# A recurrent convolution on two interleaved chains: planned readings, shared-out normalising and another order of VectorE's work

## Chip, core and metric

The kernel runs on one core of one Trainium2 chip. The metric is the device time of one execution in microseconds (us), as the median of several runs. Beside it there is one profiled execution, whose trace is read below. In the trace PE is TensorE, DVE is VectorE, ACT is ScalarE, POOL is GpSimd and SP is SyncE.

## What is computed

The input `x` is 64 images of 128 channels, 36 rows and 100 columns. It is first normalised by groups of four channels over whole images (`_gn`). Then the rows of an image are gone through from top to bottom: the output of one row is added to the next row before it is convolved along its width with nine taps. The result is added to `x`.

```python
w = jnp.transpose(kernel[:, :, 0, :], (2, 0, 1))
def conv_row(row):
    return jax.lax.conv_general_dilated(row, w, window_strides=(1,), padding=[(PAD, PAD)],
                                        dimension_numbers=('NCH', 'OIH', 'NCH'))
def step(carry, x_row):
    inp = x_row + carry
    out = jax.nn.relu(conv_row(inp) + bias[None, :, None])
    return (out, out)
_, outs = jax.lax.scan(step, jnp.zeros_like(x_rows[0]), x_rows)   # over the 36 rows
# with x normalised over groups of 4 channels x 36 x 100:  result = x + outs
```

## The kernel before

The 64 images are two chains of 32, and each chain goes through four groups of eight images, 36 rows each: 144 rows, one behind the other. Channels lie on the 128 partitions. The loop over `step` does one row of each of two "lanes". Chain 1 lags chain 0 by `LEAD` = 23 steps, so there are 167 steps in three stages. In steps 0 to 22 both lanes work on chain 0, four images each ("half steps"); in steps 23 to 143 lane 0 does chain 0 and lane 1 chain 1, eight images each; in steps 144 to 166 both lanes do halves of chain 1.

The nine taps are done as a fast convolution with three outputs at a time. For each lane and step:

- VectorE forms the input row: `input_row` (L714) adds the positive part of the last row's result in PSUM to the normalised row `xn` and writes `z`. `middle_streams` (L724, L726, L730) makes `e`, a difference in `z`, and `middle` from it. `last_difference` (L737) and `end_streams` (L744) make the last difference and `ends`.
- TensorE (`middle_products`) multiplies `e`, then the two halves of `middle`, into `y_ps`, `one_ps` and `minus_ps`: three times six instructions a lane, lane 0 and then lane 1. Then `end_products` adds both `ends` to `y_ps`, twelve instructions a lane. All are issued by L375. A bank is not written again before it was read: the first product of a row waits until `positive_part` has read that lane's plane 0.
- ScalarE (`take_one`, L493) brings `one_ps` and the bias to `plus_one`.
- VectorE takes sums and differences of `plus_one` and `minus_ps` (`outer_outputs`, L685 to L692) into `part` and `y_ps`; `inner_outputs` (L700) does the last plane and waits for the operation of `outer_outputs` just before it. `end_products` waits for `outer_outputs` and for `ends`.
- ScalarE (`positive_part`, L506 and L509) writes the positive part once the next row's `z` is done. GpSimd (`final`, L365) adds it to `x`. Its addition for lane 0 waits for lane 1's next `middle`, that for lane 1 for lane 1's next `ends`. SyncE stores three rows at a time.

ScalarE has two more tasks. It normalises three rows ahead (a "chunk"): `normalise` (L481) takes two instructions an image, and in the three steps of a chunk images 0 to 2, 3 to 5 and 6 to 7 of the next chunk are done (`NORM_AT`). The last of them releases the `z` of that chain's next chunk. And it reads the next group's images once for their statistics, half an image at a time: `take_sum` (L529) and `take_square_sum` (L538), with a small `minus_base` (L524) at an image's first half. The 16 halves of a group are taken in the group's rows 13 to 28, one half a row (`TAKES`); rows 29 to 32 turn them into scale and shift. Chain 1 does the same 23 steps later, so in three steps of every 36 both chains take a half in one step.

What orders the work is each engine's program order and its semaphores. On ScalarE a step goes: lane 0's bias, a sum, lane 1's bias, a square, the images that are "early", lane 0's positive part, a second chain's sum and square if there are any, the other images, lane 1's positive part. Early are chain 0's images in the middle stage, and in the half steps the last images of a chunk.

VectorE's order in a step is written out by hand (L810 to L832): in the middle stage lane 0's sums come first with a last difference between them and `inner_outputs`; in half steps all differences and ends come ahead of the sums. SyncE's queue loads halves, chunks and stores in the order of its own loop over `step`; the load of a half waits until the half two before it has been read.

Of the kernel before, what the change touches and what calls it, by code (L numbers as in the profile page):

```python
# [5 lines left out]
def conv_scan_kernel(nc: bass.Bass, x: bass.AP, taps: bass.AP, bias: bass.AP, out: bass.AP):  # L6
# [28 lines left out]
    CHUNKS = H // R  # L35
    ALL_CHUNKS = GROUPS * CHUNKS
    XS, NS = 3, 2
    NORM_AT = ((0, 3), (3, 6), (6, 8))

# [4 lines left out]
    BN = 2 * PIECES * 6  # L46


    TAKES = range(13, 13 + 2 * G)
    AGGREGATE, MEANS, VARIANCES, SCALES = 29, 30, 31, 32  # L50

    LANES = (0, 1)
    LEAD = H - TAKES[0]
    STEPS = ROWS + LEAD
    MIDDLE = G // 2
    HALVES = ((0, MIDDLE), (MIDDLE, G))
# [2 lines left out]
    def work(lane, step):  # L61
        if step < LEAD:
            return (0, step) + HALVES[lane]
        if step < ROWS:
            return (lane, step - LEAD * lane, 0, G)
        return (1, step - LEAD) + HALVES[lane]

# [15 lines left out]
    def before_next_group(c, step):  # L83
        g, r = divmod(step - LEAD * c, H)
        return (g, r) if g + 1 < GROUPS else None

    def taken_in(c, step):
        at = before_next_group(c, step)
        return (at[0] + 1, at[1] - TAKES[0]) if at and at[1] in TAKES else None

    x_view = x.rearrange("b c h w -> c b (h w)")
    out_view = out.rearrange("b c h w -> c b (h w)")
# [5 lines left out]
    with ctx:  # L98
# [168 lines left out]
        def _(sp):  # L267
# [51 lines left out]
            for slot in range(SLOTS, FIRST_SLOTS):  # L319
                sp.wait_ge(stat_taken[slot], uses[slot])  # L320
            for step in range(STEPS):
                for c in CHAINS:
                    taken = taken_in(c, step)
                    if taken and taken[1] + 2 < 2 * G:
                        load_half(c, taken[0], taken[1] + 2)
                    at = before_next_group(c, step)
                    if at and at[1] == AGGREGATE and at[0] + 2 < GROUPS:
                        for j in range(2):
                            load_half(c, at[0] + 2, j)
                for c in CHAINS:  # L330
                    k, part = divmod(step - LEAD * c, R)
                    if part == 0 and 0 < k <= ALL_CHUNKS:
                        store(c, k - 1)
                    if part == R - 2 and 0 < k <= ALL_CHUNKS - XS:
                        load(c, k - 1 + XS)
                if step in FIRST_LOADS:
                    load(1, FIRST_LOADS.index(step))
# [132 lines left out]
        def _(act):  # L470
# [73 lines left out]
                act.wait_ge(var_eps[c], g + 1)  # L544
                nc.scalar.activation(stat[c][:, 3, :], stat[c][:, 2, :], ACT.Sqrt).then_inc(root_ready[c], 1)

            def normalise_next(c, step):
                k, part = divmod(step - LEAD * c, R)
                if -1 <= k < ALL_CHUNKS - 1:
                    normalise(c, k + 1, *NORM_AT[part])  # L550

            act.wait_ge(warmed, 1)
            nc.scalar.activation(warm[:, 0:1], warm[:, 0:1], ACT.Sqrt)
# [10 lines left out]
            act.wait_ge(weights_loaded, 32)  # L564

            for step in range(STEPS):
                halves = [(c,) + taken_in(c, step) for c in CHAINS if taken_in(c, step)]
                alone = step < LEAD or step >= ROWS
                take_one(0, step)
                for c in CHAINS:  # L570
                    at = before_next_group(c, step)
                    if at and at[1] == SCALES:
                        roots(c, at[0] + 1)
                if halves:
                    take_sum(*halves[0])
                take_one(1, step)
                if halves:
                    take_square_sum(*halves[0])

                early = [c for c in CHAINS if not alone and c == 0  # L580
                         or (step + 1 - LEAD * c) % R == 0 and step + 1 < STEPS and work(0, step + 1)[0] == c]
                for c in early:
                    normalise_next(c, step)
                positive_part(0, step)
                for half in halves[1:]:
                    take_sum(*half)
                    take_square_sum(*half)
                for c in CHAINS:
                    if c not in early:
                        normalise_next(c, step)  # L590
                positive_part(1, step)

        @block.vector
        def _(dve):
# [213 lines left out]
                middle_streams(lane, 0)  # L808

            for step in range(STEPS):  # L810
                if LEAD <= step < ROWS:
                    outer_outputs(0, step)
                    last_difference(0, step)
                    inner_outputs(0, step)
                    last_difference(1, step)
                    end_streams(0, step)
                    end_streams(1, step)
                    outer_outputs(1, step)
                    inner_outputs(1, step)
                else:  # L820
                    last_difference(0, step)
                    last_difference(1, step)
                    end_streams(0, step)
                    end_streams(1, step)
                    outer_outputs(0, step)
                    inner_outputs(0, step)
                    outer_outputs(1, step)
                    inner_outputs(1, step)
                for c in CHAINS:
                    small_statistics(c, step)  # L830
                if step + 1 < STEPS:
                    for lane in LANES:  # L832
                        input_row(lane, step + 1)
                        middle_streams(lane, step + 1)
# [18 lines left out]
```

## Time and profile before

| | |
|---|---|
| median of 3 runs | 2223.5 us (2222.58 to 2224.07) |
| the profiled execution | 2220.57 us |
| its span, first to last instruction | 2218.8 us |
| PE busy | 2046.3 us (92%) |
| DVE busy | 1944.5 us (88%) |
| ACT busy | 1653.2 us (75%) |
| POOL busy | 560.7 us (25%) |
| mean share of the TensorE clock granted | 0.984 |
| DMA queue of SP | 354.51 MB, 49.1% of 16 engines' span |

The busy shares are means over three stages that have different limits. So the rows below are of single stages and single steps: how long a stretch lasts, what one step is made of, and which wait ends last there. "Start" times count from the first instruction.

### The profile page before, as it was taken

The page shows a single profiled execution, that of the slowest core. Times are in us where ns is not written, and L with a number is a line of the kernel's source. Part 1 is how long each engine was busy: PE and PEld are TensorE (multiplying, and loading weights), DVE is VectorE, ACT ScalarE, POOL GpSimd, SP SyncE. Part 2 cuts the span into 40 slices and gives each one's busy share as a digit, 9 for nine tenths or more (in the row PEclk, how much of TensorE's full clock was granted, in tenths as well). Part 3 has the DMA queues.
Part 4 walks back from the last instruction along what each step waited for, and adds up shares of the span by engine and source line. Part 5 has one row for each costly group of instructions (what it writes and reads, how often), then busy time and mean ns, then how long its engine had stood idle before and what let it go on. Part 6 is the DMA issues. An engine that isn't in the chain of part 4 may idle for free.

```text
span 2218.8 us, 31771 instructions
## 1 busy us (share of the span) xinstructions
PE 2046.3 (92%) x10066; PEld 1713.2 (77%) x10066; DVE 1944.5 (88%) x3864; ACT 1653.2 (75%) x3080; POOL 560.7 (25%) x341
## 2 busy tenths in 40 slices
PE   2887889999998999999998999999999999998887
PEld 0776777887886788888787778888887887887877
DVE  7887879999997999999897899989989999988997
ACT  6888887678888888568888888758888655644543
POOL 0222222222222222222222222222222222222222
PEclk7998999999999999999999999999999999999999
DMA  9575544445565656236555655425654423423221
GB/s 381 165 226 189 193 140 167 131 133 178 175 201 167 206 171 224 102 112 200 178 178 175 214 178 187 147 89 162 198 180 161 156 89 112 134 67 112 90 90 67
DMA packets 218565, 356.53 MB, mean 161 GB/s; under 512 B 5280, under 2 KB 201888, under 8 KB 218400
## 3 DMA queue, kind: packets, MB, share of 16 engines
q1 hardware_dynamic: 218400, 354.51, 49.1%
q8 instruction: 82, 1.34, 0.2%
q14 instruction: 83, 0.68, 0.1%
HBM read 236.52 MB, written 117.96 MB: 160 GB/s over the span
## 4 chain that ended last, share of the span: by engine, by line
PE 56%; DVE 24%; ACT 10%; issue 9%; DVEq 0%; DMA 0%; POOLq 0%; POOL 0%; ACTq 0%
PE y_ps L375 34%; PE minus_ps L375 11%; PE one_ps L375 10%; DVE z L714 6%; ACT xn L481 6%; DVE e L724 3%; DVE z L726 2%; ACT positive L509 2%; DVE ends L744 2%; DVE part L686 2%; DVE y_ps L700 1%; DVE e L737 1%; DVE part L685 1%; DVE y_ps L690 1%; DVE y_ps L692 1%
## 5 line engine op out<-in xcount | busy, mean ns | idle before, releaser
L365 POOL TENSOR_TENSOR xr<-positive,xr 128x800 f32<-128x800 f32 (+1 forms) x334 | 559.2, 1674 | 1652.0 <-DVE middle L730 1287.6
L375 PE MATMUL y_ps<-ends,w 128*128 128x264 f32 (+1 forms) x4008 | 804.2, 355 | 28.7 <-DVE ends L744 28.7
L375 PEld LDWEIGHTS y_ps<-ends,w 128*128 128x128 f32 x4008 | 669.8, 188 | 144.9 <-issue 44.9
L481 ACT ACTIVATE xn<-xr,norm 128x102 f32<-128x102 f32 x1528 | 767.3, 587 | 1.4 <-DVE norm L673 1.4
L375 PE MATMUL y_ps<-e,w 128*128 128x272 f32 (+1 forms) x2004 | 466.5, 369 | 72.5 <-ACT positive L506 47.7
L375 PE MATMUL minus_ps<-middle,w 128*128 128x272 f32 (+1 forms) x2004 | 458.9, 365 | 20.6 <-DVE part L686 17.4
L375 PE MATMUL one_ps<-middle,w 128*128 128x272 f32 (+1 forms) x2004 | 464.1, 368 | 0.0
L375 PEld LDWEIGHTS y_ps<-e,w 128*128 128x128 f32 x2004 | 348.2, 192 | 149.1 <-issue 56.4
L714 DVE SCALAR_TENSOR_TENSOR z<-y_ps,xn 128x864 f32<-128x864 f32 (+1 forms) x326 | 303.0, 930 | 136.8 <-PE y_ps L375 75.3
L375 PEld LDWEIGHTS minus_ps<-middle,w 128*128 128x128 f32 x2004 | 348.9, 191 | 87.2 <-DVE part L686 28.4
L506 ACT ACTIVATE positive<-y_ps 128x272 f32<-128x272 f32 (+1 forms) x334 | 163.1, 488 | 321.1 <-DVE z L714 297.2
L375 PEld LDWEIGHTS one_ps<-middle,w 128*128 128x128 f32 x2004 | 349.3, 192 | 66.5 <-DVE middle L730 3.4
L493 ACT ACTIVATE plus_one<-one_ps,bias_col 128x272 f32<-128x272 f32 (+1 forms) x334 | 148.4, 444 | 215.7 <-PE one_ps L375 215.4
L509 ACT ACTIVATE positive<-y_ps 128x528 f32<-128x528 f32 (+1 forms) x334 | 268.0, 803 | 0.0
L744 DVE SCALAR_TENSOR_TENSOR ends<-e 128x576 f32<-128x576 f32 (+1 forms) x334 | 247.7, 781 | 0.0
L724 DVE TENSOR_TENSOR e<-z 128x576 f32<-128x576 f32 (+1 forms) x334 | 225.8, 676 | 11.6
L730 DVE SCALAR_TENSOR_TENSOR middle<-z 128x576 f32<-128x576 f32 (+1 forms) x334 | 225.6, 676 | 11.5
L726 DVE TENSOR_TENSOR z<-z 128x576 f32<-128x576 f32 (+1 forms) x334 | 223.5, 669 | 0.0
L529 ACT ACTIVATE unused<-stat_in,minus_base 128x1800 bf16<-128x1800 f32 x118 | 211.9, 1796 | 1.9
L538 ACT ACTIVATE unused<-stat_in,minus_base 128x1800 bf16<-128x1800 f32 x118 | 210.9, 1787 | 0.0
L685 DVE TENSOR_TENSOR part<-plus_one,minus_ps 128x272 f32<-128x272 f32 (+1 forms) x334 | 131.1, 392 | 62.0 <-ACT plus_one L493 34.6
L737 DVE TENSOR_TENSOR e<-z 128x288 f32<-128x288 f32 (+1 forms) x334 | 182.9, 559 | 0.0
(66 smaller groups left out, 694.3 us busy)
## 6 DMA issues: line engine op xcount, KB each, us to landing
xr<-in_x SPq DMA_DIRECT2D x96, 1200.0 KB, 8.9
out<-xr SPq DMA_DIRECT2D x96, 1200.0 KB, 6.3
stat_in<-in_x SPq DMA_DIRECT2D x124, 900.0 KB, 5.1
xr<-in_x SPq DMA_DIRECT2D x4, 900.0 KB, 10.9
xr<-in_taps SPq DMA_DIRECT2D x1, 576.0 KB, 13.5
bias_col<-in_bias SPq DMA_DIRECT2D x1, 0.5 KB, 14.7
```

What stands on the lines that cost most here:

```text
L365: nc.gpsimd.tensor_tensor(x_row(c, n, lo, hi), positive[lane][:, lo:hi, :], x_row(c, n, lo, hi), ALU.add).then_inc(row_final[lane], 1)
L375: return nc.tensor.matmul(bank, weight, moving, start=start, stop=stop, skip_group_check=True)
L481: last = nc.scalar.activation(rows_n, rows, ACT.Identity, scale=norm[c][:, g % 2, 0, b:b + 1], bias=norm[c][:, g % 2, 1, b:b + 1])
L509: nc.scalar.activation(positive[lane][:, lo:hi, 1:W].rearrange("p g (k m) -> p m g k", m=M)[:, 0:2, :, :], y_ps[lane][:, 1:M, 0:S].rearran ...
L529: nc.scalar.activation(unused[:, 0, :], half_in(slot), ACT.Identity, bias=minus_base[c][:, b:b + 1], accum_out=sums[c][:, 0, half, b:b + 1 ...
L538: nc.scalar.activation(unused[:, 1, :], half_in(slot), ACT.Square, bias=minus_base[c][:, b:b + 1], accum_out=sums[c][:, 1, half, b:b + 1]) ...
L714: last = nc.vector.scalar_tensor_tensor(planes3(lane, a, b), y_ps[source][:, :, K * a:K * b], 0.0, xn_row(c, n, a, b), ALU.max, ALU.add)
L724: nc.vector.tensor_tensor(e[lane][:, 0:2, at], planes(lane, D[0], D[1], lo, hi), planes(lane, D[2], D[3], lo, hi), ALU.subtract).then_inc( ...
L726: nc.vector.tensor_tensor(planes(lane, F2, F1, lo, hi), plane(lane, D[2], lo, hi)[:, None, :].to_broadcast(shape), planes(lane, D[3], D[1] ...
L730: nc.vector.scalar_tensor_tensor(middle[lane][:, :, at], planes(lane, D[1], F1, lo, hi), 2.0, plane(lane, F2, lo, hi)[:, None, :].to_broad ...
L737: nc.vector.tensor_tensor(e[lane][:, 2, K * lo:K * hi], plane(lane, D[2], lo, hi), plane(lane, D[4], lo, hi), ALU.subtract).then_inc(e2_re ...
L744: nc.vector.scalar_tensor_tensor(ends[lane][:, :, at], e[lane][:, 0:2, at], 2.0, e[lane][:, 1:3, at], ALU.mult, ALU.subtract).then_inc(end ...
```

## The change

Four things are changed. `LEAD` stays 23, now written as a number.

Readings: a table `readings` lists for each step up to two single readings (a sum or a square is one), three from step 23 on for the second group of chain 0. Chain 0 keeps its places, rows 13 to 28, except for its second group, which now runs from step 16 to step 28. Chain 1's groups 1 to 3 start at steps 33, 69 and 105 rather than 36, 72 and 108. The first reading of a step stands behind lane 0's bias, the second behind lane 1's bias, a third ahead of lane 1's positive part. The loads of halves follow the table.

Normalising: where chain 0's chunk starts behind step 23 its eight images go as 3, 2 and 3 over the three steps; all other chunks keep 3, 3 and 2. `normalised_in` splits the images of a step into those ahead of lane 0's positive part and those behind. Chain 0 in the middle stage and chain 1 in the late stage have all ahead; chain 0 in the early stage has all but one ahead (all in the last part); chain 1 in the middle stage has all behind, but one of its last two ahead.

VectorE has one order for all steps: lane 0's sums in one go, both last differences, both ends, lane 1's sums.

```diff
-    NORM_AT = ((0, 3), (3, 6), (6, 8))
-    TAKES = range(13, 13 + 2 * G)
-    LEAD = H - TAKES[0]
+    LEAD = 23
-    def taken_in(c, step):
-        at = before_next_group(c, step)
-        return (at[0] + 1, at[1] - TAKES[0]) if at and at[1] in TAKES else None
+    readings = {step: [] for step in range(STEPS)}
+    def read_from(c, g, first, late=STEPS):
+        step = first
+        for j in range(2 * G):
+            for squares in (False, True):
+                if len(readings[step]) == (3 if step >= late else 2):
+                    step += 1
+                readings[step].append((c, g, j, squares))
+    read_from(1, 0, 0)
+    read_from(0, 1, 2 * G, late=LEAD)
+    for g in range(2, GROUPS):
+        read_from(0, g, H * (g - 1) + AGGREGATE - 2 * G)
+    for g in range(1, GROUPS):
+        read_from(1, g, H * (g - 1) + AGGREGATE + 4)
+    def norm_parts(c, k):
+        if c or R * k <= LEAD:
+            return ((0, 3), (3, 6), (6, 8))
+        return ((0, 3), (3, 5), (5, 8))
...
             for step in range(STEPS):        # SyncE
+                for c, g, j, squares in readings[step]:
+                    if squares and j + 2 < 2 * G:
+                        load_half(c, g, j + 2)
                 for c in CHAINS:
-                    taken = taken_in(c, step)
-                    if taken and taken[1] + 2 < 2 * G:
-                        load_half(c, taken[0], taken[1] + 2)
...
+            def normalised_in(c, step):      # ScalarE
+                k, at = divmod(step - LEAD * c, R)
+                if not -1 <= k < ALL_CHUNKS - 1:
+                    return None
+                first, end = norm_parts(c, k + 1)[at]
+                if step >= ROWS or c == 0 and (step >= LEAD or at == R - 1):
+                    split = end
+                elif c == 0 or at == R - 1 and step >= LEAD:
+                    split = end - 1
+                else:
+                    split = first
+                return k + 1, first, split, end
...
-                if halves:
-                    take_sum(*halves[0])
+                for reading in readings[step][:1]:
+                    read(*reading)
                 take_one(1, step)
-                if halves:
-                    take_square_sum(*halves[0])
-                early = [...]
-                for c in early:
-                    normalise_next(c, step)
+                for reading in readings[step][1:2]:
+                    read(*reading)
+                parts = [(c, normalised_in(c, step)) for c in CHAINS if normalised_in(c, step)]
+                for c, (k, first, split, end) in parts:
+                    if first < split:
+                        normalise(c, k, first, split)
                 positive_part(0, step)
-                for half in halves[1:]:
-                    take_sum(*half)
-                    take_square_sum(*half)
-                for c in CHAINS:
-                    if c not in early:
-                        normalise_next(c, step)
+                for c, (k, first, split, end) in parts:
+                    if split < end:
+                        normalise(c, k, split, end)
+                for reading in readings[step][2:]:
+                    read(*reading)
                 positive_part(1, step)
...
             for step in range(STEPS):        # VectorE
-                if LEAD <= step < ROWS:
-                    outer_outputs(0, step)
-                    last_difference(0, step)
-                    inner_outputs(0, step)
-                    last_difference(1, step)
-                    end_streams(0, step)
-                    end_streams(1, step)
-                    outer_outputs(1, step)
-                    inner_outputs(1, step)
-                else:
-                    last_difference(0, step)
-                    last_difference(1, step)
-                    end_streams(0, step)
-                    end_streams(1, step)
-                    outer_outputs(0, step)
-                    inner_outputs(0, step)
-                    outer_outputs(1, step)
-                    inner_outputs(1, step)
+                outer_outputs(0, step)
+                inner_outputs(0, step)
+                last_difference(0, step)
+                last_difference(1, step)
+                end_streams(0, step)
+                end_streams(1, step)
+                outer_outputs(1, step)
+                inner_outputs(1, step)
```

## Rows read from the trace of the kernel before

**Rows 1.** Stretches: us, then busy us (count) of PE, PEld, DVE, ACT, POOL; clock.

```profile
54.91:62.65 7.74, 7.48 (x58) 6.76 (x57) 7.08 (x23) 5.37 (x10) 0.00 (x0) 0.95 0.64 235
62.65:148.41 85.76, 72.16 (x543) 67.35 (x542) 72.65 (x198) 72.34 (x142) 20.01 (x18) 0.96 0.54 170
54.91:288.54 233.63, 188.94 (x1386) 175.84 (x1384) 187.59 (x524) 198.37 (x385) 48.93 (x44) 0.94 0.60 192
304.82:666.93 362.11, 356.27 (x1566) 293.25 (x1565) 328.37 (x589) 288.61 (x524) 98.31 (x52) 1.00 0.50 161
666.93:720.77 53.84, 45.13 (x182) 35.82 (x181) 37.81 (x71) 46.62 (x76) 11.28 (x6) 0.94 0.53 162
1181.60:1236.35 54.75, 45.24 (x182) 35.77 (x181) 37.76 (x72) 46.59 (x77) 11.31 (x6) 0.94 0.51 158
```

**Rows 2.** Timeline, steps 73 and 74: start, us, engine, line, operation, count, [idle before].

```profile
1002.19 1.54 PE L375 MATMUL y_ps<-e,w 128*128 128x272 f32 x6
...
1006.59 0.44 DVE L685 TENSOR_TENSOR part<-plus_one,minus_ps 128x272 f32<-128x272 f32 x1 [0.17 <-ACT plus_one L493]
...
1007.97 0.81 DVE L737 TENSOR_TENSOR e<-z 128x288 f32<-128x288 f32 x1
...
1010.44 5.51 PE L375 MATMUL y_ps<-ends,w 128*128 128x264 f32 x24
1010.75 0.43 DVE L685 TENSOR_TENSOR part<-plus_one,minus_ps 128x272 f32<-128x272 f32 x1
...
1011.43 3.03 ACT L481 ACTIVATE xn<-xr,norm 128x102 f32<-128x102 f32 x6
...
1011.79 0.43 DVE L692 TENSOR_TENSOR y_ps<-part,y_ps 128x264 f32<-128x264 f32 x1
...
1012.32 0.45 DVE L700 SCALAR_TENSOR_TENSOR y_ps<-y_ps,part 128x272 f32<-128x272 f32 x1
1013.48 1.06 DVE L714 SCALAR_TENSOR_TENSOR z<-y_ps,xn 128x864 f32<-128x864 f32 x1 [0.71 <-PE y_ps L375]
...
1014.58 0.76 DVE L724 TENSOR_TENSOR e<-z 128x576 f32<-128x576 f32 x1
...
1015.69 2.01 ACT L481 ACTIVATE xn<-xr,norm 128x102 f32<-128x102 f32 x4
1015.79 1.54 PE L375 MATMUL y_ps<-e,w 128*128 128x272 f32 x6
...
1017.74 1.06 DVE L714 SCALAR_TENSOR_TENSOR z<-y_ps,xn 128x864 f32<-128x864 f32 x1 [0.94 <-ACT xn L481]
```

**Rows 3.** Waits: who waited for whom, total us, times, longest.

```profile
DVE z L714 <- ACT xn L481: 56.6, 45, 4.5
```

**Rows 4.** Timeline of a late half step, 152.

```profile
2077.82 0.61 DVE L714 SCALAR_TENSOR_TENSOR z<-y_ps,xn 128x432 f32<-128x432 f32 x1
...
2081.80 1.18 POOL L365 TENSOR_TENSOR xr<-positive,xr 128x400 f32<-128x400 f32 x1 [5.79 <-DVE middle L730]
...
2082.02 1.66 DVE L744 SCALAR_TENSOR_TENSOR ends<-e 128x288 f32<-128x288 f32 x2
...
2083.59 0.28 DVE L685 TENSOR_TENSOR part<-plus_one,minus_ps 128x136 f32<-128x136 f32 x1
...
2084.94 2.87 PE L375 MATMUL y_ps<-ends,w 128*128 128x132 f32 x24
...
2086.66 0.61 DVE L714 SCALAR_TENSOR_TENSOR z<-y_ps,xn 128x432 f32<-128x432 f32 x1
```

**Rows 5.** Timeline of step 0, VectorE's ends.

```profile
58.31 0.82 DVE L744 SCALAR_TENSOR_TENSOR ends<-e 128x288 f32<-128x288 f32 x2
```

**Rows 6.** Groups by line and shape: count, busy us, mean ns, idle before.

```profile
L529 ACT ACTIVATE unused<-stat_in,minus_base 128x1800 bf16<-128x1800 f32 x118 | 211.9, 1796 | 1.9
```

**Rows 7.** Timeline of step 2, the last of a chunk's three early steps.

```profile
79.66 2.01 ACT L481 ACTIVATE xn<-xr,norm 128x102 f32<-128x102 f32 x4
...
81.70 0.61 DVE L714 SCALAR_TENSOR_TENSOR z<-y_ps,xn 128x432 f32<-128x432 f32 x1 [2.26 <-ACT xn L481]
```

More of the change, by code:

```diff
@@ L545, in roots, with read @@
                 nc.scalar.activation(stat[c][:, 3, :], stat[c][:, 2, :], ACT.Sqrt).then_inc(root_ready[c], 1)
[L547 to L550, printed above, removed]
+            def read(c, g, j, squares):
+                if squares:
+                    take_square_sum(c, g, j)
+                else:
+                    take_sum(c, g, j)
+            def normalised_in(c, step):
[7 more added lines that the diff above has]
+                    split = end - 1
+                else:
+                    split = first
+                return k + 1, first, split, end
             act.wait_ge(warmed, 1)
@@ L566, in _ @@
             for step in range(STEPS):
-                halves = [(c,) + taken_in(c, step) for c in CHAINS if taken_in(c, step)]
-                alone = step < LEAD or step >= ROWS
                 take_one(0, step)
@@ L573, in _ @@
                         roots(c, at[0] + 1)
-                if halves:
-                    take_sum(*halves[0])
+                for reading in readings[step][:1]:
+                    read(*reading)
                 take_one(1, step)
-                if halves:
-                    take_square_sum(*halves[0])
-                early = [c for c in CHAINS if not alone and c == 0
-                         or (step + 1 - LEAD * c) % R == 0 and step + 1 < STEPS and work(0, step + 1)[0] == c]
-                for c in early:
-                    normalise_next(c, step)
-                positive_part(0, step)
-                for half in halves[1:]:
-                    take_sum(*half)
-                    take_square_sum(*half)
-                for c in CHAINS:
-                    if c not in early:
-                        normalise_next(c, step)
+                for reading in readings[step][1:2]:
[4 more added lines that the diff above has]
+                        normalise(c, k, first, split)
+                positive_part(0, step)
+                for c, (k, first, split, end) in parts:
[3 more added lines that the diff above has]
+                    read(*reading)
                 positive_part(1, step)
```

## The prediction

> **What bounds the kernel now.** I read the stages first, then single steps, then who waited for whom. A "step" is one pass of the loop over `step`; I time it from one lane-0 difference `e` (L724) to the next.
>
> In the middle stage (steps 23 to 143, both lanes full) TensorE is the bound: steps 24 to 49 take 362.11 us, and TensorE is busy for 356.27 of them [rows 1]. Its own work is 13.60 us a step, from one first product to the next, 1002.19 to 1015.79 [rows 2]. 26 steps of 13.60 would be 353.6; of the other 8.5, 7.7 are eight steps of 14.56, one in three, and some 0.8 the four steps with a group's statistics. The reason stands at 1017.74: lane 1's input row `z` waits 0.94 us for ScalarE's last two normalised images, which are queued behind lane 0's positive part (four instructions from 1015.69, 2.01 us). That wait came 45 times, 56.6 us in all [rows 3]. Beside this, two groups of three steps in which both chains take readings last 53.84 and 54.75 us [rows 1], where 3 x 13.60 + 0.96 = 41.76 is the rule: 12.1 and 13.0 us lost.
>
> In the early stage (steps 0 to 22, two half-size lanes, 233.63 us) no engine is full. Nine undisturbed steps, 1 to 9, take 85.76, or 28.59 per three; ScalarE is busy 72.34 of them [rows 1], 24.1 per three. In the late stage (144 to 166) a step takes 8.84: 2077.82 to 2086.66 between input rows [rows 4]. Here VectorE is held up: its `ends` pair takes 1.66 us beside GpSimd, against 0.82 for the same pair in step 0 [rows 5], when GpSimd was not busy at all (POOL 0.00) and the whole step took 7.74 [rows 1].
>
> **The change, part by part.** The sum is made against the profiled execution: 2220.57 us, of which 2218.8 are the span. The median of the runs is 2.9 above it.
>
> *Double readings go.* Chain 1 now reads in steps 33 to 48, 69 to 84, 105 to 120, chain 0 in 49 to 64 and 85 to 100: the two meet end to end. The middle's two trios give back 12.1 + 13.0 = **-25.1**. The loads from SyncE's queue move with the readings, two steps ahead of their use as now, and nothing else in that queue changes place; I cost them at nothing, covered by the 27 us or so that two steps take.
>
> *Three halves move out of the early stage.* It held 26 halves of an image and keeps 23. A half is a sum and a square of 1.80 us each [rows 6], started some 1.78 apart: 3.56. The stage is at 233.63 against 23/3 x 28.59 = 219.2, so 14.4 us above its rule; I take the work itself, 3 x 3.56 = **-10.7**, and leave the rest (chain 1's first images) where it is.
>
> *They return as third readings in steps 23 to 28.* A third reading stands behind the images that follow lane 0's positive part and ahead of lane 1's. Where three images stand there (steps 23, 24, 26, 27) lane 1's positive part, then lane 0's bias, then its sums on VectorE come 1.78 later. With three images there already now, the sums wait 0.17 for the bias (1006.59) [rows 2], so none of the 1.78 is covered on VectorE. The ends' products are wanted at 1010.44, 3.85 behind the first sum. In the new order sums (1.57 to `inner`, 1010.75 to 1012.32), `inner`, two last differences and lane 0's ends take some 3.5, so 0.3 is covered: 1.46 x 4 = **+5.8**. Where one image stands there (25, 28) it is no later than three images now: nothing. Bounds: 0, and twice this if the lateness runs on.
>
> *Chain 1's last images are split, chain 0 gets three in its last part.* In a step with s mod 3 = 1 one image of chain 1 now follows the positive part in place of two. Lane 1's `z` was 0.94 late behind two images of 1.0, so it is on time: 40 steps x 0.96 = **-38.4**. In return chain 0's parts are 3, 2, 3, and its last three all stand ahead of the positive part in steps s mod 3 = 2, where the next `z` of lane 0 waits for them. ScalarE's run starts 9.24 after the first product (1011.43), behind the second reading, and three images take 3.03: ready at 12.27. Lane 0's `z` is wanted at 11.29 (1013.48, after waiting 0.71 for TensorE) [rows 2]. It comes 1.0 late. `e` starts 1.10 after `z` and lasts 0.76, and the products start 1.21 after its start (1014.58, 1015.79), so about 0.40 of that is slack: 0.60 stall, and some 0.09 more at `middle`: 0.69. It is paid only where two or more readings stand ahead: 26 of the 40 steps (10 in 33 to 64, 10 in 69 to 100, 5 in 105 to 120, and step 26): **+17.8**. Bounds: 0, and 1.2 a step if the lateness reaches the ends' products too.
>
> *VectorE's order, middle.* Lane 0's `inner` moves ahead of its last difference. It must then wait for the operation just before it: on lane 1, where it already stands so, it starts 0.53 behind its predecessor instead of about 0.35. But the last difference, 0.81 now beside GpSimd (1007.97), comes when GpSimd is done, and should last about 0.44. Both hide under TensorE: 0. The Trainium skill (VectorE: DVE Perf Modes, section "The DRAIN you can't avoid") says that a semaphore between chained VectorE operations costs nothing extra; the 0.53 speaks against it, and by the page the sum would stay the same, since VectorE has 0.71 to spare.
>
> *VectorE's order, half steps.* This is the large one. Now: differences, ends (held by GpSimd to 1.66), and only then lane 0's sums at 2083.59, 5.77 after `z`; the ends' products start at 2084.94 and the next `z` 1.72 later [rows 4]. After: the sums can start once VectorE has both `middle`s out, 3.76 after `z` (5.77 less 1.57 for the ends and 0.44 for the differences), which is also when lane 0's products are done. They and `inner` read PSUM, beside GpSimd's 1.18, which starts 3.98 after `z` (2081.80) and so is over near 5.1. Sums and `inner` end near 5.02; differences 0.44; lane 0's ends 0.45, no longer held; products at about 6.0; next `z` at 7.72. So **8.84 - 7.72 = 1.12 a step, 23 late steps: -25.8**. Step 0, at 7.74 without GpSimd, is the nearest row, and it agrees. All images now stand ahead of lane 0's positive part there and end at about 8.3, when it may start (8.35): covered, but with nothing left over. Bounds: 8.84 (nothing won) and about 7.2 (60 products at the 2.87 / 24 of the ends).
> The Trainium skill (SBUF — State Buffer, "Who interferes with whom") gives the rule: GpSimd and a VectorE instruction with two SBUF inputs exclude one another for a whole instruction. The trace agrees, 1.66 against 0.82.
>
> *Early steps.* Here ScalarE takes over. Its 24.1 per three steps is a floor. To this I add what it must wait: in the third step two images end the run (four instructions, 2.01 us) and lane 0's `z` starts only behind them, at 81.70 [rows 7]; the positive part cannot start until that `z` is done, 0.65, then lane 1's waits 0.35 for its own, and 0.4 goes in small waits. 24.1 + 1.4 = 25.5 against 28.59: 3.1 x 23/3 = **-23.7**. Bounds: 24.1 (-34) and 28.6 (0). Step 23, 16.28 now since ScalarE still has chain 1's first images to do, gives some **-2**.
>
> **Sum.** -25.1 - 10.7 + 5.8 - 38.4 + 17.8 - 25.8 - 23.7 - 2 = -102. Span 2218.8 - 102 = 2117, profiled time 2118.5, median **2121 us**.
>
> **Rivals.**
> 1. *ScalarE's three images cost more than their stall.* The late `z` drags `e`, `middle`, the bias and the ends' products: 1.5 a step in place of 0.69, 26 x 0.81 = 21: 2142. For: VectorE has only 0.71 to spare in a step. Against: 0.25 to 0.4 of cover at each hand-over. Chance 0.15.
> 2. *The half steps win nothing.* The blocked pair only moves: differences and ends meet GpSimd's other addition. Late stage unchanged: 2121 + 26 = 2147. For: GpSimd adds twice a step. Against: its second waits for the ends of lane 1 and so lies beside PSUM work. Chance 0.08.
> 3. *The plan does not part the chains* (a load or a statistic late, readings meeting again): the 25.1 stay: 2146. Against: GpSimd, SyncE and the loads have steps in hand. Chance 0.05.
> 4. *Better*: the three images hide, and the early stage reaches its floor: 2121 - 17.8 - 10.7 = 2093. Chance 0.12.
> 5. *Slower.* VectorE stands at lane 0's sums in every half step, because bias or products are late, with differences and ends of both lanes queued behind, and TensorE waits for those. To end above the time before, each of 46 half steps must lose 2.3 us on my forecast; with 2.5 it is 2236. It decides from sums starting about 6 us after `z`, not 3.76. Step 0's 7.74 and a free ScalarE in the late stage speak against it; for it, that the sums come with no time in hand. Chance 0.02.
> 6. *No change*, 2223: all that is moved lies off the busiest engine. The Trainium skill (Perfetto Trace Analysis, "Identifying the Most-Contended Engine") says to work on the engine with the highest occupancy first, which is TensorE. Against: TensorE is busy 188.94 of 233.63 us early and 45.24 of 54.75 in a double trio [rows 1]. Chance 0.01.
>
> **How the numbers follow.** My forecast, 2104 to 2136, has 0.57. The range reaches over rivals 1 to 3 and to half of 4: 2098 to 2148. About 0.2% (4.4 us) is what a measurement of this kernel can tell from no change. Faster by more: 0.57 + 0.15 + 0.08 + 0.05 + 0.12 = 0.97; within: 0.01; slower: 0.02.
>
> **What would show it.** Right: late steps near 7.7 with `ends` at 0.4 to 0.45 each; no step above 15.5 in the middle but the last; 13.60 in steps without readings, whatever s mod 3; in s mod 3 = 2 with readings, 14.2 to 14.4 with lane 0's `z` waiting for `xn`. Wrong: `z` never waiting there (rival 4), waits at the ends' products (1), GpSimd still beside `ends` (2), or VectorE idle ahead of the sums by more than 1 us in half steps (5).

## The result and the profile after

The changed kernel takes 2128.1 us (median of 4 runs, 2127.1 to 2128.6) where the kernel before takes 2223.0 in the same comparison: a ratio of 0.957, with a 95% interval of 0.956 to 0.959. That is 95 us less; the forecast was 2121, 102 less. The profiled execution took 2127.97 us with a span of 2126.3.

The stretches of the trace after, with the same columns as [rows 1] (us; then busy us and count of PE, PEld, DVE, ACT and POOL; clock, DMA share, GB/s). They are steps 0 to 22, 1 to 9, 23 to 28, 29 to 49, the two trios 50 to 52 and 86 to 88, and 145 to 165:

```profile
54.67:258.86 204.19, 173.09 (x1385) 164.08 (x1384) 168.60 (x524) 188.46 (x374) 45.67 (x44) 0.99 0.64 207
62.41:140.43 78.02, 66.84 (x543) 63.40 (x542) 64.97 (x198) 72.38 (x144) 18.70 (x18) 1.00 0.60 187
258.86:349.44 90.58, 83.55 (x355) 65.70 (x356) 73.48 (x133) 81.49 (x143) 20.95 (x12) 1.00 0.57 185
349.44:639.46 290.02, 288.02 (x1266) 236.79 (x1265) 260.54 (x478) 238.79 (x430) 79.37 (x42) 1.00 0.52 165
639.46:681.01 41.55, 41.15 (x182) 33.77 (x181) 37.55 (x72) 35.81 (x64) 11.35 (x6) 1.00 0.62 185
1137.50:1179.05 41.55, 41.15 (x182) 33.76 (x181) 37.52 (x72) 35.80 (x64) 11.35 (x6) 1.00 0.61 185
1946.05:2110.54 164.49, 158.46 (x1262) 148.60 (x1261) 150.19 (x462) 90.52 (x227) 43.52 (x42) 1.00 0.31 101
```

The reader is to see three things. The two trios are ordinary steps now, 41.55 us each with TensorE busy for 41.15. A late step is 164.49 / 21 = 7.83 us, where it was 8.84. And nine early steps take 78.02 us with ScalarE busy for 72.38: ScalarE's work is what it was (72.34 of 85.76 [rows 1]), and much of the time around it has gone. Of the stages, only steps 23 to 28 became longer, 90.58 us against 85.22.

The clock column rose as well, from 0.94 to 0.99 in the early stage and from 0.94 to 1.00 in the trios. The trace of the kernel before speaks against the clock as the cause. Its steps 3 and 4 take the same time at 0.81 and at 1.00:

```profile
82.34:91.19 8.85, 8.33 (x57) 8.34 (x58) 8.07 (x23) 5.74 (x11) 2.22 (x2) 0.81 0.14 58
91.19:100.02 8.83, 7.80 (x62) 7.13 (x61) 8.07 (x22) 8.33 (x17) 2.22 (x2) 1.00 0.82 244
```

In its second trio the step at 1.00 took 18.11 us, those at 0.91 18.45 and 18.20. So at most some tenths of a microsecond of the 4 that such a step lost go with the clock.

By stage, timed from one lane-0 `e` to the next:

| steps | before | after | change | forecast |
|---|---|---|---|---|
| 0 to 22 | 233.63 | 204.19 | -29.4 | -34.4 |
| 23 to 28 | 85.22 | 90.58 | +5.4 | +3.5 |
| two trios of double readings | 108.59 | 83.10 | -25.5 | -25.6 |
| the others of 29 to 142 | 1507.8 | 1489.1 | -18.7 | -18.7 |
| 143 | 16.78 | 15.82 | -1.0 | -1.0 |
| 144 to the end | 211.9 | 188.8 | -23.1 | -25.8 |

The forecasts are the prediction's terms, laid on the stages where they fall: 23 to 28 are -2 for step 23, +5.8 for third readings, and -0.96 + 0.69 for step 26; "the others" hold 36 steps that lose 0.96 and 23 that pay 0.69.

In the middle the wait that was foretold is there. This is step 38 (s mod 3 = 2, with two readings) in the timeline of the changed kernel: start, us, engine, line, operation, count, idle time before. Line numbers have moved; `z` is L745, `e` L755, the images L501, lane 1's bias L513.

```profile
474.50 1.54 PE L395 MATMUL y_ps<-e,w 128*128 128x272 f32 x6
...
481.57 0.49 ACT L513 ACTIVATE plus_one<-one_ps,bias_col 128x272 f32<-128x272 f32 x1 [1.65 <-PE one_ps L395]
481.96 1.78 ACT L558 ACTIVATE unused<-stat_in,minus_base 128x1800 bf16<-128x1800 f32 x1
...
483.74 2.99 ACT L501 ACTIVATE xn<-xr,norm 128x102 f32<-128x102 f32 x6
486.76 1.06 DVE L745 SCALAR_TENSOR_TENSOR z<-y_ps,xn 128x864 f32<-128x864 f32 x1 [1.73 <-ACT xn L501]
487.85 0.76 DVE L755 TENSOR_TENSOR e<-z 128x576 f32<-128x576 f32 x1
488.67 0.50 PE L395 MATMUL y_ps<-e,w 128*128 128x272 f32 x1 [0.41 <-DVE e L755]
```

ScalarE's images start 9.24 after the first product, the three end at 12.23, and lane 0's `z` starts at 12.26, 1.73 us after VectorE was ready. The next first product comes 14.17 after the last one, 0.57 beyond 13.60. The row to look at for a remedy is the first of ScalarE: it stood idle for 1.65 us waiting for TensorE before lane 1's bias, with a reading in hand.

In half steps GpSimd no longer meets the ends. Step 147, as in [rows 4]:

```profile
1953.24 0.61 DVE L745 SCALAR_TENSOR_TENSOR z<-y_ps,xn 128x432 f32<-128x432 f32 x1 [0.34 <-PE y_ps L395]
...
1957.01 0.30 DVE L716 TENSOR_TENSOR part<-plus_one,minus_ps 128x136 f32<-128x136 f32 x1
1957.22 1.03 POOL L385 TENSOR_TENSOR xr<-positive,xr 128x400 f32<-128x400 f32 x1 [4.38 <-DVE middle L761]
...
1958.68 0.82 DVE L775 SCALAR_TENSOR_TENSOR ends<-e 128x288 f32<-128x288 f32 x2
1959.28 2.94 PE L395 MATMUL y_ps<-ends,w 128*128 128x132 f32 x24 [0.28 <-DVE ends L775]
...
1961.07 0.61 DVE L745 SCALAR_TENSOR_TENSOR z<-y_ps,xn 128x432 f32<-128x432 f32 x1 [0.34 <-PE y_ps L395]
```

The sums start 3.77 after `z` (5.77 before), GpSimd's addition is over at 1958.25, and the pair of ends takes 0.82 in place of 1.66.

### The profile page after: what moved, and what is told of

Same layout as the page of the kernel before. It is cut to its first block, busy times and chain, and to the rows that moved or that the text cites. A ratio compares the mean times of both kernels' runs of the same rounds, so it can differ in the third digit from the quotient of the medians.

```text
span 2126.3 us, 31771 instructions
## 1 busy us (share of the span) xinstructions
PE 2019.9 (95%) x10066; PEld 1696.4 (80%) x10066; DVE 1875.2 (88%) x3864; ACT 1651.0 (78%) x3080; POOL 554.2 (26%) x341
## 4 chain that ended last, share of the span: by engine, by line
PE 71%; ACT 14%; DVE 10%; issue 4%; DMA 0%; DVEq 0%; POOLq 0%; POOL 0%; ACTq 0%
PE y_ps L395 41%; PE one_ps L395 16%; PE minus_ps L395 14%; ACT xn L501 7%; ACT unused L558 4%; DVE z L745 3%; DVE e L755 2%; ACT unused L549 1%; DVE z L757 1%; ACT positive L529 1%; DVE e L768 1%; ACT positive L526 0%; DVE bn L643 0%; DVE ends L775 0%; DVE middle L761 0%
## 5 line engine op out<-in xcount | busy, mean ns | idle before, releaser
L385 POOL TENSOR_TENSOR xr<-positive,xr 128x800 f32<-128x800 f32 (+1 forms) x334 | 552.8, 1655 | 1565.8 <-DVE middle L761 1203.1
L395 PE MATMUL y_ps<-ends,w 128*128 128x264 f32 (+1 forms) x4008 | 803.2, 355 | 14.4 <-DVE ends L775 13.8
L501 ACT ACTIVATE xn<-xr,norm 128x102 f32<-128x102 f32 x1528 | 766.1, 582 | 1.4 <-DVE norm L704 1.4
L395 PE MATMUL y_ps<-e,w 128*128 128x272 f32 (+1 forms) x2004 | 459.8, 365 | 42.1 <-DVE e L755 25.0
L395 PE MATMUL one_ps<-middle,w 128*128 128x272 f32 (+1 forms) x2004 | 458.1, 364 | 0.0
L395 PE MATMUL minus_ps<-middle,w 128*128 128x272 f32 (+1 forms) x2004 | 451.4, 361 | 0.0
L395 PEld LDWEIGHTS y_ps<-e,w 128*128 128x128 f32 x2004 | 342.0, 189 | 120.6 <-DVE e L755 53.2
L745 DVE SCALAR_TENSOR_TENSOR z<-y_ps,xn 128x864 f32<-128x864 f32 (+1 forms) x326 | 303.0, 930 | 127.5 <-PE y_ps L395 74.8
L395 PEld LDWEIGHTS one_ps<-middle,w 128*128 128x128 f32 x2004 | 342.7, 189 | 67.3 <-DVE middle L761 8.6
L513 ACT ACTIVATE plus_one<-one_ps,bias_col 128x272 f32<-128x272 f32 (+1 forms) x334 | 148.2, 444 | 232.4 <-PE one_ps L395 232.3
L755 DVE TENSOR_TENSOR e<-z 128x576 f32<-128x576 f32 (+1 forms) x334 | 225.7, 676 | 11.6
L775 DVE SCALAR_TENSOR_TENSOR ends<-e 128x576 f32<-128x576 f32 (+1 forms) x334 | 209.6, 669 | 0.0
L731 DVE SCALAR_TENSOR_TENSOR y_ps<-y_ps,part 128x272 f32<-128x272 f32 (+1 forms) x334 | 137.2, 411 | 35.1 <-DVE y_ps L723 0.5
L716 DVE TENSOR_TENSOR part<-plus_one,minus_ps 128x272 f32<-128x272 f32 (+1 forms) x334 | 132.7, 397 | 34.4 <-ACT plus_one L513 14.1
## 6 DMA issues: line engine op xcount, KB each, us to landing
bias_col<-in_bias SPq DMA_DIRECT2D x1, 0.5 KB, 14.2
```

Source lines behind the costliest of these rows:

```text
L385: nc.gpsimd.tensor_tensor(x_row(c, n, lo, hi), positive[lane][:, lo:hi, :], x_row(c, n, lo, hi), ALU.add).then_inc(row_final[lane], 1)
L395: return nc.tensor.matmul(bank, weight, moving, start=start, stop=stop, skip_group_check=True)
L501: last = nc.scalar.activation(rows_n, rows, ACT.Identity, scale=norm[c][:, g % 2, 0, b:b + 1], bias=norm[c][:, g % 2, 1, b:b + 1])
L745: last = nc.vector.scalar_tensor_tensor(planes3(lane, a, b), y_ps[source][:, :, K * a:K * b], 0.0, xn_row(c, n, a, b), ALU.max, ALU.add)
L755: nc.vector.tensor_tensor(e[lane][:, 0:2, at], planes(lane, D[0], D[1], lo, hi), planes(lane, D[2], D[3], lo, hi), ALU.subtract).then_inc( ...
L775: nc.vector.scalar_tensor_tensor(ends[lane][:, :, at], e[lane][:, 0:2, at], 2.0, e[lane][:, 1:3, at], ALU.mult, ALU.subtract).then_inc(end ...
```

## Experiments

The change is tested as three parts: the readings, the normalising (parts and splits together) and VectorE's order. Each is taken alone on the kernel before, and the order is undone in the changed one; then single waits are moved. The three kernels with the third reading moved ahead of the images ran four times each, the other eight once, beside one run of the kernel before on the same chip: 2221.3 us for the three parts alone and for GpSimd moved, 2222.7 for the rest. Over all rounds the kernel before took 2215 to 2224 us, so a difference of a few us is read from the stages of the traces and not from the totals.

### VectorE's order alone

```diff
-                if LEAD <= step < ROWS:
...
-                else:
...
+                outer_outputs(0, step)
+                inner_outputs(0, step)
+                last_difference(0, step)
+                last_difference(1, step)
+                end_streams(0, step)
+                end_streams(1, step)
+                outer_outputs(1, step)
+                inner_outputs(1, step)
```

> The kernel before with VectorE's new order in all steps and nothing else. Theory: the order frees the ends from GpSimd, but in two of three half steps ScalarE still has three images ahead of lane 1's positive part and lane 0's bias (bias 4.6 us behind the input row in place of 3.1), so the sums cannot start at 3.8 us. Late steps go 8.9, 8.9, 7.8; the early stage stays near 234; the middle stays. About 2214. Rival: the order alone brings what the changed kernel has, 7.83 in every late step: the late stage 23 us shorter, 2198 or less.

Measured 2199.7, 21.6 less than before. The late steps go 9.03, 9.02, 7.83 as the theory has it: 5.5 us in steps 145 to 165 in place of the 21 of the whole change. The timeline of a late step with three images shows the wait that took the place of GpSimd:

```profile
2019.64 2.98 ACT L481 ACTIVATE xn<-xr,norm 128x102 f32<-128x102 f32 x6
...
2022.53 0.33 ACT L506 ACTIVATE positive<-y_ps 128x136 f32<-128x136 f32 x1
...
2023.06 0.33 ACT L493 ACTIVATE plus_one<-one_ps,bias_col 128x136 f32<-128x136 f32 x1
2023.42 0.30 DVE L685 TENSOR_TENSOR part<-plus_one,minus_ps 128x136 f32<-128x136 f32 x1 [1.15 <-ACT plus_one L493]
```

Six image instructions, then lane 1's positive part, then lane 0's bias, and VectorE idle for 1.15 us before the sums, with differences and ends queued behind. But the theory, about 2214, was 14 us off, and these lie in the middle, where it expected nothing: every third step fell from 14.56 to 14.20. There, in the kernel before, lane 1's late `z` made the ends' products wait for `ends`, and the new order brings these out sooner. The wait in step 74, first before and then with the new order:

```profile
1024.93 5.58 PE L375 MATMUL y_ps<-ends,w 128*128 128x264 f32 x24 [0.73 <-DVE ends L744]
...
1019.57 5.58 PE L375 MATMUL y_ps<-ends,w 128*128 128x264 f32 x24 [0.36 <-DVE ends L744]
```

### The order undone in the changed kernel

> The changed kernel with VectorE's two old orders. Theory: half steps are bound by VectorE's ends beside GpSimd again: late steps 8.84 (23 us), early steps 0.3 to 0.5 longer (8 us); in the middle the ends' products wait some 0.25 us in the 25 steps behind a late input row (6 us): about 2165. Rival: with the images out of the way the order no longer matters, 2130 to 2140.

The edit puts the two old orders back. Measured 2162.5, close to the theory:

```profile
62.56:235.27 172.71, 144.47 (x1150) 135.18 (x1148) 155.35 (x435) 154.56 (x306) 42.32 (x38) 1.00 0.64 206
280.31:1931.93 1651.62, 1637.08 (x7163) 1336.91 (x7162) 1503.01 (x2714) 1310.74 (x2378) 449.87 (x238) 1.00 0.51 164
1958.59:2144.09 185.50, 159.12 (x1266) 148.93 (x1265) 169.32 (x462) 90.58 (x226) 46.66 (x42) 1.00 0.26 87
```

Those are steps 1 to 19, 24 to 142 and 145 to 165: 7.8, 3.7 and 21.0 us more than with the new order (164.91, 1647.94 and 164.49). The middle was expected to lose 6 and lost 3.7. So the order is worth 34 us with the other parts in place, 22 without them.

### GpSimd moved instead of VectorE

```diff
-                    pool.wait_ge(ends_ready[1] if lane else middle_ready[1], step + 2)
+                    half_steps = step + 1 < LEAD or step + 1 >= ROWS
+                    pool.wait_ge(ends_ready[1] if lane or half_steps else middle_ready[1], step + 2)
```

> The kernel before, but in half steps GpSimd's addition for lane 0 waits for lane 1's ends and so no longer meets VectorE's ends; VectorE's order stays. Theory (the meeting is what costs): ends 0.45 us each, a late step 8.84 - 0.84 = 8.0 us, 19 us in the late stage, the early stage 5 to 15 shorter: about 2192. Rival (the late start of the sums is what costs): late steps stay at 8.84, 2223.

Measured 2203.1. In the late stage, 174.32 us for 21 steps against 185.55:

```profile
2031.31 0.82 DVE L745 SCALAR_TENSOR_TENSOR ends<-e 128x288 f32<-128x288 f32 x2
2032.07 0.29 DVE L686 TENSOR_TENSOR part<-plus_one,minus_ps 128x136 f32<-128x136 f32 x1
2032.27 2.03 POOL L366 TENSOR_TENSOR xr<-positive,xr 128x400 f32<-128x400 f32 x2 [5.98 <-DVE ends L745]
```

With nothing changed in VectorE's order the ends take 0.82, and the steps without three images behind the positive part are 8.00 us long, as worked out. So the meeting with GpSimd costs 0.84 of the 1.0 a late step won; the remaining 0.17, to 7.83, comes with the new order, in which the sums start earlier. The other two steps of a chunk stay at 8.4 to 8.6 here; the theory had left out that ScalarE's images hold them, as above. So the late stage won 14 us where 19 were expected, and all steps together 18 where some 29 were.

### Readings alone, normalising alone

> The kernel before with the table of readings and its loads alone; images and VectorE as before. Theory: the two trios of double readings lose 25 us, the early stage the 10.7 us of three halves, steps 23 to 28 pay 5 to 9 for third readings: about 2195. Rival: the doubles were a symptom of something else in those steps (statistics, loads): the trios stay above 50 us and the time above 2210.

The edit is the table with its loads and places on ScalarE. Measured 2191.9, 29.4 less: the second trio is 41.76 us, an ordinary one, the early stage is 10.4 shorter (10.7 expected), and steps 24 to 28 are 74.63 against 68.94.

> The kernel before with the new parts and splits of the images alone. Theory: in the middle, steps s mod 3 = 2 without readings lose their 0.96 (some 14 of 40), those with readings exchange 0.96 for 0.75: 18 us; half steps stay at 8.84 since VectorE's order bounds them there, the early stage wins a few us: about 2201. Rival: the splits alone bring the half steps down too: below 2185.

Here `norm_parts` and `normalised_in` alone are taken over. Measured 2185.0, 36.4 less, 16 more than the theory had. The total alone would fit the rival; the late stage decides against it, since steps 145 to 165 stay at 185.53. Steps 24 to 142 win 20.7 (18 expected), 4.2 of it in the two trios. What was missed is the early stage, 221.11 against 233.63: not "a few us" but 12.5. Most of it is in the third step of each chunk (step 5 falls from 10.74 to 9.21, steps 3 and 4 stay at 8.84): with two images ahead of lane 0's positive part in the second step, ScalarE comes to the third step's work earlier.

The three parts alone are worth 21.6 + 29.4 + 36.4 = 87.4 us, together 94.9. Steps 145 to 165 show the joint part plainly: 5.5 us by the order and nothing by the images, but 21.1 by both. One takes GpSimd out of the way and the other ScalarE; with one of them left, the step waits for that one.

### Chain 0's parts 3, 3, 2

```diff
-        return ((0, 3), (3, 5), (5, 8))
+        return ((0, 3), (3, 6), (6, 8))
```

> The changed kernel with chain 0's parts 3, 3, 2 again, so that four images stand ahead of lane 0's positive part in steps s mod 3 = 1 and two in s mod 3 = 2. Theory: lane 0's input row is no longer late, but the fourth image makes the positive part, the image behind it and lane 1's input row 0.9 us late one step earlier, so it only moves: 2126 to 2133. Rival: the late input row of lane 0 is the whole price and the fourth image hides: 25 x 0.75 = 19 us less, 2109.

Measured 2116.0, between the two: 12 us better than the changed kernel. Steps 29 to 49 take 287.87 us in place of 290.02. Step 59, with four images ahead of lane 0's positive part; here lane 1's input row is a plain copy, since a new group begins:

```profile
755.79 3.96 ACT L501 ACTIVATE xn<-xr,norm 128x102 f32<-128x102 f32 x8
...
759.64 0.53 ACT L526 ACTIVATE positive<-y_ps 128x272 f32<-128x272 f32 x1
...
760.31 1.61 PE L395 MATMUL y_ps<-e,w 128*128 128x272 f32 x6
...
761.81 1.05 DVE L741 COPY z<-xn 128x864 f32<-128x864 f32 x1 [0.66 <-ACT xn L501]
```

Three such steps lose about 0.33 us, against 0.75 in the changed kernel. The fourth image does move lateness, but to two places. TensorE's first product starts 0.14 behind the end of lane 0's positive part, which the fourth image holds up: 0.24 of the 0.33 is lost there, by TensorE's start times against those of the same step in the next experiment. And lane 1's input row waits 0.66 for ScalarE (0.94 in the kernel before [rows 2]); this costs only 0.09, at the ends' products. So the theory had the mechanism, but at less than half of its price.

### Both readings ahead of lane 1's bias

```diff
+                ahead = 2 if LEAD <= step < ROWS else 1
-                for reading in readings[step][:1]:
+                for reading in readings[step][:ahead]:
                     read(*reading)
                 take_one(1, step)
-                for reading in readings[step][1:2]:
+                for reading in readings[step][ahead:2]:
```

> The changed kernel, in steps 23 to 143 both readings of a step ahead of lane 1's bias, where ScalarE now waits 1 to 2 us for TensorE. Theory: the images start at 7.7 after the first product rather than 9.24 in the steps s mod 3 = 2, three of them end at 10.7, before the input row is wanted at 11.29: 13.60 in those 25 steps, 19 us less, 2109. Rival: lane 1's bias, 0.3 to 0.8 late, delays lane 1's sums and the ends' products, and nothing is won or some 5 to 10 us lost: 2128 to 2138.

Measured 2108.3. Step 59 again, a step with s mod 3 = 2 and two readings:

```profile
758.29 1.54 PE L395 MATMUL y_ps<-e,w 128*128 128x272 f32 x6
...
763.64 1.78 ACT L558 ACTIVATE unused<-stat_in,minus_base 128x1800 bf16<-128x1800 f32 x1
...
765.42 0.47 ACT L513 ACTIVATE plus_one<-one_ps,bias_col 128x272 f32<-128x272 f32 x1
765.79 3.03 ACT L501 ACTIVATE xn<-xr,norm 128x102 f32<-128x102 f32 x6
...
769.58 1.06 DVE L746 SCALAR_TENSOR_TENSOR z<-y_ps,xn 128x864 f32<-128x864 f32 x1 [0.76 <-PE y_ps L395]
```

The images start at 7.50 and `z` waits for TensorE again, at 11.29. Steps 29 to 49 take 286.27 us, and TensorE is busy for all of them. The rival's delay costs nothing: lane 1's bias is 0.06 late here and about 1.0 where three images stand behind the positive part, but those steps still take 13.60, so lane 1's sums have that much time.

### Where a third reading stands

The edit, against the experiment just above:

```diff
-                for reading in readings[step][ahead:2]:
+                for reading in readings[step][ahead:]:
                     read(*reading)
...
-                for reading in readings[step][2:]:
-                    read(*reading)
```

> As both_ahead, and in steps 23 to 28 the third reading directly behind lane 1's bias, ahead of all images, in place of ahead of lane 1's positive part. Theory (a third reading costs by its place, since lane 1's positive part holds TensorE's first product of that lane): the positive part comes 3.4 after the first product and its reader is wanted at 4.1, so the six steps drop from 15.1 to the 14.0 to 14.3 of ScalarE's own work: 4 to 6 us less than both_ahead's 2108, 2103. Rival (it is ScalarE's work that is too much, wherever it stands): 15 us a step as now, 2107 to 2110.

Measured 2105.3 (2104.4 to 2105.9), a ratio to before of 0.949 (0.947 to 0.950). That is not told apart from both_ahead by the totals, which come from two chips; the stage tells: steps 23 to 28 take 85.76 us against 89.04 in both_ahead and 90.58 in the changed kernel, 3.3 less where 4 to 6 were expected. Five of the six are at 13.4 to 15.1; step 26 is at 15.7, since there the third reading stands ahead of the images that release lane 0's `z`. So its place counts, for most of it. What a third reading did ahead of lane 1's positive part is seen in step 25 of the changed kernel:

```profile
293.07 1.78 ACT L558 ACTIVATE unused<-stat_in,minus_base 128x1800 bf16<-128x1800 f32 x1
...
294.85 0.51 ACT L526 ACTIVATE positive<-y_ps 128x272 f32<-128x272 f32 x1
...
295.50 1.61 PE L395 MATMUL y_ps<-e,w 128*128 128x272 f32 x6 [0.93 <-ACT positive L526]
```

### The early stage

> The changed kernel with the readings of steps 0 to 22 over 8 columns in place of 1800: this leaves most of these groups' statistics out. Theory: ScalarE bounds the early stage, so it drops from 8.7 us a step to the 7.83 of the late steps; with chain 1's first images in steps 20 to 22 the stage takes 183 to 186 in place of 204: about 2109. Rival: the order of VectorE and TensorE bounds it there: the stage stays above 198, 2122 or more.

Measured 2110.5; the stage takes 186.41 us, three steps 23.7, so ScalarE's work is what separates the early from the late steps.

```profile
54.86:241.27 186.41, 174.00 (x1384) 163.40 (x1384) 167.48 (x524) 123.25 (x374) 45.55 (x44) 1.00 0.69 231
```

In the changed kernel the third step of a chunk shows where ScalarE does not work (step 5):

```profile
103.85 2.02 ACT L501 ACTIVATE xn<-xr,norm 128x102 f32<-128x102 f32 x4
106.55 0.35 ACT L526 ACTIVATE positive<-y_ps 128x136 f32<-128x136 f32 x1 [0.68 <-DVE z L745]
106.75 0.52 ACT L529 ACTIVATE positive<-y_ps 128x264 f32<-128x264 f32 x1
108.43 0.36 ACT L526 ACTIVATE positive<-y_ps 128x136 f32<-128x136 f32 x1 [1.16 <-DVE z L745]
```

Two attempts at these waits. The first moves an image out of the third step (parts 3, 4, 1 in the early stage):

> As third_before_images, and in the early stage chain 0's chunks go 3, 4 and 1 in place of 3, 3 and 2. Theory (ScalarE waits in the third step of each chunk because the next input row stands behind its last two images): with one image there, the waits of 1.4 us in three steps halve, 0.7 x 7 chunks = 5 us less, 2098. Rival (ScalarE's work alone counts): the fourth image in the second step delays lane 0's positive part by what is won later, no difference to third_before_images.

Measured 2104.5 against 2105.3, with steps 1 to 19 at 164.93 us against 164.92: nothing. The rival was right. The two waits, for lane 0's and lane 1's `z`, stay in the third step, since no image and no reading stands between the two positive parts there. The second puts that step's second reading between them; the edit is against the experiment with the third reading moved:

```diff
+                behind = 1 if step < LEAD and step % R == R - 1 else 3
-                for reading in readings[step][ahead:]:
+                for reading in readings[step][ahead:behind]:
                     read(*reading)
...
                 positive_part(0, step)
+                for reading in readings[step][behind:]:
+                    read(*reading)
```

> As third_before_images, and in the early stage's steps 2, 5, 8, ... (the last of a chunk) the second reading stands between the two positive parts, where ScalarE waits 0.7 us for lane 0's input row and 1.3 us for lane 1's. Theory (what the early stage loses beside ScalarE's work is these two waits): images end 1.8 earlier, the input row is bound by VectorE, the reading fills the wait for lane 1's, and a chunk's three steps take 25.0 to 25.3 in place of 26.0: 5 to 7 us less, about 2099. Rival: the reading delays lane 1's positive part and lane 0's bias, and the three steps stay at 26: 2105.

Measured 2099.7 (2098.6 to 2100.0), a ratio to before of 0.945 (0.944 to 0.947): 28 us less than the changed kernel. A chunk's three steps take 24.8 to 25.0 us in place of 25.8 to 26.05. This is the best of the kernels run.

## Why the prediction was right, and by how much its terms were off

*The bound of the middle* was read rightly. The trios gave back 25.5 (forecast 25.1 and the 0.5 of the every-third rule), and "the others" came out on the forecast, -18.7. The late `z` cost 0.57 at the first product and some 0.2 in the next step, where 0.60 and 0.09 were forecast: 14.56 + 13.39 + 13.60 = 41.55 for three steps against the 41.49 worked out. Of the signs named, `ends` at 0.82 a pair, 13.60 without readings and no step of 24 to 142 above 15.35 came; a late step of 14.2 to 14.4 came as 14.56 with 13.39 behind it. That ScalarE's 9.24 start could be had earlier was to be read in the same step of the kernel before, where lane 1's bias waits 0.93 us for TensorE at 1009.27 with the second reading queued behind it, and was not seen.

*Half steps.* The chain of times behind one `z` came almost as written: sums at 3.77 (3.76), products of the ends at 6.04 (6.0), next `z` 1.79 behind them (1.72). The sum is 7.83 in place of 7.72, and 23 steps of 0.11 are nearly all of the 2.7 us missing in the late stage. That GpSimd is the larger part of the cause was shown by moving GpSimd alone, 0.84 of the 1.0 a step; that ScalarE would hold the steps if its images stayed was shown by the order alone.

*VectorE's order in the middle, priced at 0,* was worth 3.7 us in the changed kernel. In the kernel before it was worth 0.36 in every third step. It hides under TensorE only where both input rows are on time, which the prediction took for granted.

*Early steps: the largest miss, 5.0 us.* Of the wait term, 1.4 us in three steps, the part "then lane 1's waits 0.35 for its own" was mis-sized: it is 1.16, because in the third step nothing stands between the positive parts. The kernel before shows the same wait, just behind [rows 7]:

```profile
84.22 0.35 ACT L506 ACTIVATE positive<-y_ps 128x136 f32<-128x136 f32 x1 [1.16 <-DVE z L714]
```

The three steps came to 25.8 to 26.05 in place of 25.5, some 3 us in the stage. The other 2 lie in steps 20 to 22 with chain 1's first images. About half of that goes with the clock: step 22 took 13.10 us with a mean granted clock of 0.87, but 12.03 with 1.00 in both_ahead, which has the same program up to there. Filling the wait won 6.1 us in steps 1 to 19, which bears out its size.

*Third readings: 5.8 forecast; 23 to 28 came out 1.8 above.* The price was taken from VectorE's sums; TensorE in fact waited first at lane 1's first product for the positive part, 0.93 in the row shown, and the two steps with one image, priced at nothing, were late as well: 25 and 28 took 15.11 and 15.35, where 13.60 is the rule.

The rivals: ScalarE's three images did not spread, 0.75 a step and not 1.5 (1); GpSimd did not come back (2); the chains parted (3). The better case (4) did not come by itself, since `z` did wait; what it priced was won afterwards by moving one reading in the middle and one in the early stage. Of (5), VectorE standing at the sums, the mechanism exists: it is what vector_order_alone shows, at 1.15 us a step, and the shared-out images take it away. Against (6), TensorE is the busiest engine before (92%) and after (95%), with 10066 products in both: none of its work was taken away, only part of its waits.

## What to carry to other kernels

An operation moved to suit one engine pays in full only when the other engines that end their wait at the same place have been moved too; look for the wait that comes next behind the one removed, and price the parts together. When work must be put into an engine's order, put it where that engine waits for another, not ahead of what the busiest engine waits for: one reading a step on the other side of a 1.65 us wait was worth 20 us, another in a gap of 1.16 some 6. And where two inputs feed the busiest engine in turn, keep the first on time and let lateness fall on the second: here lane 0's input row, 0.97 late, cost 0.75 us, and lane 1's, which waited 0.66, cost 0.09.

## What the runs showed of the hardware

VectorE's `ends`, with two inputs in SBUF, stood still beside GpSimd's addition: in step 152 of the kernel before the first of the pair took 1.29 us where it takes 0.45 alone, and ended 0.31 us behind GpSimd's addition; the pair took 1.66 in place of 0.82, GpSimd 1.18 in place of 1.03. VectorE's sums, which have at least one input in PSUM, took 0.29 to 0.30 beside GpSimd's addition in step 147 and 0.29 without. The Trainium skill (SBUF — State Buffer, "Who interferes with whom") has that rule: a VectorE instruction with two SBUF inputs contends with a GpSimd instruction that reads SBUF, one with at most one SBUF input does not. The traces agree. Here it decides where the work of GpSimd, busy for 25% of the span, is placed.
